# Attention kernel: the mask bias of the turned scores is written into PSUM by ScalarE instead of by an identity matmul

## The edit

The identity matmul that put the bias into a `ps_t` bank is gone, with its bf16 identity. In its place ScalarE copies `bias_c` (128x512, bf16) into the bank, right behind the exp of the head that used the bank last (`put_bias`); it waits for that exp to be done, and TensorE waits for the copy. The matmuls of the scores add onto it as before; eight small matmuls open the two banks once at the start. On ScalarE the exp now comes ahead of most other work of its slot, the taking of v and the copies of `k_first` among it. `take_k` is split: k is taken from PSUM in slot 7 and cast in slot 8 (both in slot 6 before), GpSimd's low part of k goes from slot 8 to 9. The context is taken in slot 6 instead of 5, and the output projection and residual of stages 1 and 2 go one slot later.

```diff
@@ -45,15 +45,15 @@
 
 
 AT = {
-    "pe_turn_sums": (3, 3), "dve_normalise": (3, 3), "pe_turn_ctx": 5, "act_take_ctx": 5,
-    "pe_project_out": ((9, 9), (6, 6), (6, 6)), "dve_residual": (10, 7), "dve_norm": 7, "pool_rstd": 9,
+    "pe_turn_sums": (3, 3), "dve_normalise": (3, 3), "pe_turn_ctx": 5, "act_take_ctx": 6,
+    "pe_project_out": ((9, 9), (7, 7), (7, 7)), "dve_residual": (10, 8), "dve_norm": 8, "pool_rstd": 9,
     "dve_norm_out": (11, 14, 15), "pe_hidden": (9, 10, 10, 11), "act_relu": (9, 10, 10, 11),
     "pe_ffn_out": (12, 13, 14, 14), "dve_ffn_residual": (14, 15),
     "act_max_hi": (8, 0), "dve_max_lo": (9, 1), "pe_turn_max": (10, 3), "act_take_max": (10, 3),
     "pe_weigh": (8, 0), "act_take_sums": (9, 1),
     "pool_bias": 1, "pool_hand_over": 14, "pool_bias_t": 14, "pe_count": 3, "dve_some": 3,
-    "pe_q": (4, 4), "dve_take_q": 4, "act_part_q": 5, "pool_lo_q": 6, "pe_k": (5, 5), "act_take_k": 6, "pool_lo_k": 8,
-    "act_k_first": (13, 4), "pe_v": (12, 13), "act_take_v": 1, "act_x_hi": 14, "pool_x_lo": 14,
+    "pe_q": (4, 4), "dve_take_q": 4, "act_part_q": 5, "pool_lo_q": 6, "pe_k": (5, 5), "act_take_k": 7, "act_part_k": 8, "pool_lo_k": 9,
+    "act_first_bias": (12, 13), "act_k_first": (13, 4), "pe_v": (12, 13), "act_take_v": 1, "act_x_hi": 14, "pool_x_lo": 14,
 }
 SCALE = HEAD ** -0.5
 BLOCKED = -2.0 ** 100
@@ -166,6 +166,11 @@
 def second(slot):
 
     return slot // 2 % 2
+
+
+def pair_at(slot):
+
+    return slot // 4 * 2 + slot % 2
 
 
 def head_of(slot):
@@ -214,7 +219,6 @@
         raw8 = raw32[:].bitcast(U8)[:, :, :, 0:TOKENS]
         some = sb("some", [P, TOKENS], BF16)
         bias = two("bias", [P, HALVES, TOKENS], BF16)
-        ident16 = sb("ident16", [P, P], BF16)
         bias_a = sb("bias_a", [P, HALVES, TOKENS], BF16)
         qf = sb("qf", [P, HALVES, TOKENS])
         kf = sb("kf", [P, HALVES, TOKENS])
@@ -263,7 +267,7 @@
         only_in, table_set = sem("only_in"), sem("table_set")
         late_in, last_in, ffn_in = sem("late_in"), sem("last_in"), sem("ffn_in")
         w_hi, w_lo_first, w_lo_late, x_hi, x_lo = sem("w_hi"), sem("w_lo_first"), sem("w_lo_late"), sem("x_hi"), sem("x_lo")
-        const_set, ident_set, k_cols_set = sem("const_set"), sem("ident_set"), sem("k_cols_set")
+        const_set, k_cols_set = sem("const_set"), sem("k_cols_set")
         in_ready, mask_ready = sem2("in_ready"), sem2("mask_ready")
         stack_ready = [sem2(f"stack_ready_{j}_") for j in range(BLOCKS)]
         m_ready = [sem2(f"m_ready_{j}_") for j in range(BLOCKS)]
@@ -273,6 +277,7 @@
         sums_turned, ctx_turned, o_mm = sem("sums_turned"), sem("ctx_turned"), sem("o_mm")
         hid_mm, ffn_mm = sem("hid_mm"), sem("ffn_mm")
         bias_set, bias_a_set, some_set, handed = sem("bias_set"), sem("bias_a_set"), sem("some_set"), sem("handed")
+        bias_put, t_opened = sem("bias_put"), sem("t_opened")
         q_out, k_out, v_out = sem("q_out"), sem("k_out"), sem("v_out")
         q_hi, k_hi, q_lo, k_lo, k_first_set = sem("q_hi"), sem("k_hi"), sem("q_lo"), sem("k_lo"), sem("k_first_set")
         max_set, max_hi, max_lo, m_out = sem("max_set"), sem("max_hi"), sem("max_lo"), sem("m_out")
@@ -489,16 +494,13 @@
                 if slot == 0:
                     if c.u_min == 0:
                         pe.wait_ge(signs_in, 16 * SIGNS)
-                        pe.wait_ge(ident_set, 1)
-                    reached(pe, handed, c, 1, 1)
                 if slot % BLOCK_SLOTS == 0:
                     landed(pe, m_ready[j], c, 16)
                 reached(pe, exp_done, c, HEADS, slot - 1)
                 if slot < 1:
                     reached(pe, exp_done, c, HEADS, HEADS + slot - 1, back=1)
                 if not second(slot):
-                    mm(ps_t[slot % 2][:], ident16[:], bias_c[c.p][:].rearrange("p t q -> p (t q)"), start=True, stop=False,
-                       skip_group_check=True)
+                    reached(pe, bias_put, c, PAIRS, pair_at(slot) + 1)
                 k_stack = (k_second if second(slot) else k_first)[j][c.p]
                 for k in range(HALVES):
                     last = mm(ps_t[slot % 2][:, k * TOKENS:(k + 1) * TOKENS],
@@ -632,6 +634,10 @@
                 pe.wait_ge(late_in, 16 * LATE)
 
             pe.wait_ge(const_set, CONSTS)
+            for i in range(2):
+                for q in range(4):
+                    last = mm(ps_t[i][:, q * P:(q + 1) * P], ones[:], ones[:], start=(q == 0), stop=True, skip_group_check=True)
+                last.then_inc(t_opened, 1)
             run_steps(pe, step, {1: lambda: pe.wait_ge(wo_in, 16), 4: all_of_late})
 
 
@@ -766,8 +772,6 @@
                     dve.wait_ge(w_hi, i + 1)
                     nc.vector.tensor_tensor(w[0][c][:, 1], landing(0, c), w[0][c][:, 0].bitcast(F32), ALU.subtract
                                             ).then_inc(w_lo_first, 1)
-                dve.wait_ge(ident_in, 16)
-                nc.vector.tensor_copy(ident16[:], ident[:]).then_inc(ident_set, 1)
 
             def step(e, a, b, c, d):
                 for k in range(HEADS):
@@ -809,6 +813,8 @@
                 for m in range(HALVES):
                     nc.scalar.activation(kf[:, m], ps_a[:, m * TOKENS:(m + 1) * TOKENS], ACT.Identity,
                                          bias=col(a.stage, "k")[:, m:m + 1], scale=sign[:, 0:1]).then_inc(k_out, 1)
+
+            def part_k(a):
                 reached(act, k_out, a, HALVES, HALVES)
                 copied_before(a)
                 nc.scalar.copy(k_parts[:, 0], kf[:]).then_inc(k_hi, 1)
@@ -868,6 +874,17 @@
                 nc.scalar.activation(probs[:, block_of(slot), slot % BLOCK_SLOTS], ps_t[slot % 2][:], ACT.Exp,
                                      scale=SCALE).then_inc(exp_done, 1)
 
+            def put_bias(c, slot):
+
+                reached(act, handed, c, 1, 1)
+                if c.u_min == 0 and slot < 2:
+                    act.wait_ge(t_opened, slot + 1)
+                if slot < 2:
+                    reached(act, exp_done, c, HEADS, HEADS + slot - 1, back=1)
+                else:
+                    reached(act, exp_done, c, HEADS, slot - 1)
+                nc.scalar.copy(ps_t[slot % 2][:], bias_c[c.p][:].rearrange("p t q -> p (t q)")).then_inc(bias_put, 1)
+
             def take_sums(c, half):
                 reached(act, pv_mm, c, BLOCKS, half + 1)
                 if half == 0:
@@ -892,31 +909,37 @@
                 for k in range(HEADS):
                     if d.valid and k == AT["act_take_sums"][1]:
                         take_sums(d, 1)
-                    if b.valid and k == AT["act_take_v"]:
-                        take_v(b)
                     for j, of in ((0, b), (1, c)):
                         if of.valid and k == AT["act_max_hi"][j]:
                             set_max_hi(of, j)
                     for j, of in ((0, b), (1, c)):
                         if of.valid and k == AT["act_take_max"][j]:
                             take_max(of, j)
+                    if k < LAG and c.valid:
+                        exp(c, k + FIRST_T)
+                        if second(k + FIRST_T) and k + FIRST_T + 2 < HEADS:
+                            put_bias(c, k + FIRST_T + 2)
+                    if k in AT["act_first_bias"] and b.valid:
+                        put_bias(b, AT["act_first_bias"].index(k))
+                    if k >= LAG and b.valid:
+                        exp(b, k - LAG)
+                    if b.valid and k == AT["act_take_v"]:
+                        take_v(b)
                     for j, of in ((0, a), (1, b)):
                         if of.valid and k == AT["act_k_first"][j]:
                             set_k_first(of, j)
                     if a.valid and k == AT["act_part_q"]:
                         part_q(a)
+                    if d.valid and k == AT["act_take_ctx"]:
+                        take_ctx(d)
                     if a.valid and k == AT["act_take_k"]:
                         take_k(a)
+                    if a.valid and k == AT["act_part_k"]:
+                        part_k(a)
                     if e.valid and k == AT["act_x_hi"]:
                         split_x(e)
-                    if k < LAG and c.valid:
-                        exp(c, k + FIRST_T)
-                    if k >= LAG and b.valid:
-                        exp(b, k - LAG)
                     if c.valid and k == AT["act_take_sums"][0]:
                         take_sums(c, 0)
-                    if d.valid and k == AT["act_take_ctx"]:
-                        take_ctx(d)
                     if d.valid and d.stage == 1:
                         for m2 in range(4):
                             if k == AT["act_relu"][m2]:
```

## The program it belongs to

```python
q = (xq @ Wq + bq).reshape(b, lq, h, dk).transpose(0, 2, 1, 3)
k = (xkv @ Wk + bk).reshape(b, -1, h, dk).transpose(0, 2, 1, 3)
v = (xkv @ Wv + bv).reshape(b, -1, h, dk).transpose(0, 2, 1, 3)
scores = jnp.einsum('bhqd,bhkd->bhqk', q, k) / jnp.sqrt(jnp.float32(dk))
scores = jnp.where(mask, scores, jnp.float32(-1000000000.0))
prob = jax.nn.softmax(scores, axis=-1)
out = jnp.einsum('bhqk,bhkd->bhqd', prob, v)
```

## The kernel as it stood

| | |
|---|---|
| time, median of 3 runs (range) | 768.23 us (761.42 to 769.01) |
| profiled execution, its own time | 770.43 us |
| profiled execution, span | 768.6 us |
| TensorE matmul busy | 693.6 us (90%) |
| VectorE busy | 405.4 us (53%) |
| ScalarE busy | 435.5 us (57%) |
| GpSimd busy | 260.8 us (34%) |
| identity matmuls (L500), 192 of them | 75.2 us, 392 ns each |
| turned scores (L504), 768 of them | 194.3 us |
| exp (L868), 384 of them | 223.8 us, 598 ns each |
| share of the chain of waits: TensorE, ScalarE | 75%, 9% |

### Profiler output for the unedited kernel

One profiled execution on the slowest core, in us unless ns is written; L12 is line 12 of the kernel. 1 busy time (PEld: TensorE's weight loads), 2 busy tenths in 40 slices (PEclk: granted clock), 3 DMA queues, 4 the chain that ended last, 5 costly groups with the idle time before them and its releaser, 6 DMA issues.

```text
span 768.6 us, 16594 instructions
## 1 busy us (share of the span) xinstructions
PE 693.6 (90%) x5328; PEld 571.2 (74%) x5328; DVE 405.4 (53%) x1323; ACT 435.5 (57%) x859; POOL 260.8 (34%) x289
## 2 busy tenths in 40 slices
PE   3589999998989899999999999999999999999983
PEld 2577778676767778888888888878787777777652
DVE  2266557565655754435353535352526777668522
ACT  2256667565665765555645655554545766576440
POOL 4635335323332442314040514132222554451111
PEclk9779999998999999999999999999999999999986
DMA  3555554439444534223241515141424544544010
GB/s 108 98 110 116 129 132 103 87 85 248 84 99 124 126 79 118 71 77 90 56 103 42 138 36 139 43 140 41 132 43 125 139 87 133 141 91 93 15 43 14
DMA packets 83427, 74.52 MB, mean 97 GB/s; under 512 B 16048, under 2 KB 82480, under 8 KB 83360
## 3 DMA queue, kind: packets, MB, share of 16 engines
q1 hardware_dynamic: 79968, 68.19, 37.2%
q10 hardware_dynamic: 2272, 2.95, 1.3%
q0 software_dynamic: 1120, 2.53, 1.1%
HBM read 28.69 MB, written 6.29 MB: 46 GB/s over the span
## 4 chain that ended last, share of the span: by engine, by line
PE 75%; ACT 9%; issue 6%; DVE 4%; DMA 3%; POOL 2%; SPq 1%; ACTq 0%; DVEq 0%; POOLq 0%
PE ps_a L419 13%; PE ps_o L519 12%; PE ps_s L462 10%; PE ps_t L504 9%; PE ps_d L585 7%; PE ps_d L574 7%; PE ps_d L548 4%; PE ps_t L500 4%; ACT probs L868 3%; PE ps_d L531 2%; PE ps_d L555 2%; ACT hid L882 2%; DVE qf L661 2%; DMA k_second<-k_parts 2%; PE ps_a L482 1%
## 5 line engine op out<-in xcount | busy, mean ns | idle before, releaser
L868 ACT ACTIVATE probs<-ps_t 128x512 f32<-128x512 f32 x384 | 223.8, 598 | 207.3 <-PE ps_t L504 205.5
L679 DVE CUSTOM_DVE_ANT_0 ps_s<-ps_s,bias 128x256 f32<-128x256 f32 x384 | 155.5, 447 | 154.5 <-PE ps_s L462 151.5
L673 DVE TENSOR_REDUCE mx<-ps_s 128x2 f32<-128x512 f32 x192 | 132.1, 688 | 133.0 <-PE ps_s L462 132.7
L504 PE MATMUL ps_t<-q_stack,k_first 100*128 100x256 f32 x384 | 113.7, 378 | 0.0
L519 PE MATMUL ps_o<-probs,v_c 128*32 128x256 f32 x1536 | 103.3, 415 | 0.7 <-ACT probs L868 0.7
L462 PE MATMUL ps_s<-k_second,q_stack 96*128 96x256 f32 x384 | 92.8, 324 | 7.7 <-DVE mx L679 7.7
L504 PE MATMUL ps_t<-q_stack,k_second 100*128 100x256 f32 x384 | 80.6, 292 | 15.5 <-ACT probs L868 15.5
L462 PE MATMUL ps_s<-k_first,q_stack 96*128 96x256 f32 x384 | 84.9, 304 | 5.3 <-ACT k_first L841 5.0
L997 POOL COPY bias_c<-bias_a 128x512 bf16<-128x512 bf16 x24 | 14.7, 611 | 215.6 <-issue 143.7
L462 PEld LDWEIGHTS ps_s<-k_first,q_stack 96*128 96x128 f32 x384 | 60.7, 196 | 26.8 <-issue 21.9
L504 PEld LDWEIGHTS ps_t<-q_stack,k_first 100*128 100x128 f32 x384 | 75.8, 197 | 5.0
(11 more groups left out here) (109 smaller groups left out, 1056.2 us busy)
## 6 DMA issues: line engine op xcount, KB each, us to landing
q_stack<-q_parts SPq DMA_DIRECT2D x144, 128.0 KB, 3.2
k_second<-k_parts SPq DMA_DIRECT2D x144, 128.0 KB, 3.6
x_wait<-res SPq DMA_DIRECT2D x16, 256.0 KB, 2.8
xq<-x_wait SPq DMA_DIRECT2D x16, 256.0 KB, 3.2
xkv<-in_ctx SPq DMA_DIRECT2D x16, 256.0 KB, 3.8
res<-x_wait SPq DMA_DIRECT2D x16, 256.0 KB, 2.7
raw<-in_mask SPq DMA_DIRECT2D x16, 256.0 KB, 4.2
xq<-in_x SPq DMA_DIRECT2D x16, 128.0 KB, 2.9
```

The lines of the kernel that those rows point to most:

```text
L504: last = mm(ps_t[slot % 2][:, k * TOKENS:(k + 1) * TOKENS], k_stack[0:MAX_ROWS, pair_of(slot), k * P:(k + 1) * P], q_stack[j][c.p][0:MAX_R ...
L673: nc.vector.tensor_reduce(mx[b.p][:, :, place[0], place[1], place[2]], ps_s[slot % 2][:].rearrange("p (t q) -> p t q", t=HALVES), AXIS.X, ...
L679: nc.vector.tensor_tensor_reduce(at, at, bias[b.p][:, q], 1.0, -HUGE, ALU.add, ALU.max, mx[b.p][:, q, place[0], place[1], place[2]:place[2 ...
L868: nc.scalar.activation(probs[:, block_of(slot), slot % BLOCK_SLOTS], ps_t[slot % 2][:], ACT.Exp, scale=SCALE).then_inc(exp_done, 1)
```

## Timing with the edit

The edit cost 9.4% of the run time.

The kernel after the change takes 835.8 us (median of 4 runs, 831.95 to 842.52) against 767.84 us before: a ratio of 1.0938, 95% interval 1.088 to 1.0996. It is 68 us slower, and lies 64 us above the range that was given. Executions in a slower state of the chip (one of the four with the copies put aside, two of a set of the kernel before) are left out of both.

A forecast was written before the change was run, and what follows sets the result against it. The prediction took TensorE to bound the kernel, as far as ScalarE keeps up. From 768 us it took 46 (identity matmuls) and 7 (new order), added 5 and 29 of new waits, and gave 749 us, range 729 to 772.

The forecast's parts named there:

- That TensorE bounds the kernel: Whole kernel: TensorE busy 182.5 and 195.8 of 200 us in two stretches, so time cut there shortens the end.
- 0.24 us per identity matmul: TensorE's stream: 0.47 us with the identity matmul against 0.23 us without, saved 192 times, 46 us.
- The copies priced at 111 us: ScalarE: 192 added copies, each like a 0.58 us copy of the same shape, without overlap with the exp.
- The new waits put at 34 us: TensorE's waits for ScalarE: 5 us in stage 1, 29 us in the 16 units of stages 0 and 2.
- 15 points more: ScalarE's busy share, 64% and 56% in the two stretches, was to rise by about this much.
- such bursts: ScalarE's slots of k_first and x's casts, already without a gap, where TensorE must wait, two slots ahead of the exp.
- the 1.8 us per unit: New waits counted for each of the 16 units of stages 0 and 2, 29 us in all.
- The new order's gain, 7 us: ScalarE's new order shortens waits such as 1.39 us for an exp: 0.3 us in each of 24 units.
- The counter-case: ScalarE bounds stages 0 and 2 (3.5 us new waits per unit) or k's later cast delays k_first: about 778 us.
- the 53 us that TensorE was to save: The two credits: 46 us of identity matmuls and 7 us of waits shortened by the new order.

## Review

### Why the prediction was wrong

It forecast 749 us, faster by 19; the kernel took 835.8 us, slower by 68. The main cause is the time that the copies hold ScalarE. With the new order of ScalarE's work alone, identity matmuls kept and no copies, the kernel takes 763.5 us, no more than before. With 192 copies on ScalarE added whose result nothing reads, and TensorE's work left as it was (no wait of TensorE for a copy is in its trace), it takes 830.8 us. That is 67 us, nearly all of the 68. TensorE in these two kernels (first without the copies; the spans are 763.2 and 828.8 us):

```profile
PE 683.5 (90%) x5250; PEld 563.6 (74%) x5328; DVE 421.5 (55%) x1323; ACT 438.7 (57%) x859; POOL 260.9 (34%) x289
...
PE 707.4 (85%) x5250; PEld 579.0 (70%) x5328; DVE 414.0 (50%) x1323; ACT 551.2 (67%) x1051; POOL 261.2 (32%) x289
```

Of the 66 us between the spans, TensorE stands still for 42 and is busy for 24 longer with the same matmuls; the clock lost grows by 22 us (15.6 to 38.0).

Against the sum of 749 us, the order gave some 5 us less than was counted, the copies cost 33 us more, and the matmuls taken out gave nothing where 46 us were counted: together 84 of the 87 us by which the forecast was off.

Point by point:

1. **That TensorE bounds the kernel, so that time taken out of its stream shortens the end: wrong, and the costliest step.** The prediction made it depend on ScalarE keeping up, and then credited the whole of it. As work on TensorE the size was fair: 0.24 us per identity matmul, 46 us in all. But with ScalarE loaded, taking them out is worth nothing measurable: with copies of 16 columns on ScalarE the kernel takes 789.3 us with them and 786.7 us without, and with full copies written where nothing reads them 830.8 and 829.2 us. That is 46 us less work for 2 to 3 us less time. In the pair with short copies the traces show where it went. TensorE's wait for v grows from 18.7 to 23.4 us, for VectorE's row maximum from 14.4 to 20.6, for k_first from 3.7 to 8.9, for the context from 15.5 to 17.4 (18 us together), and the clock lost from 15.8 to 36.3 us (20 us, nearly all of it while TensorE works). About 5 us are not assigned. What the removal would give with ScalarE unloaded was not run, since something must put the bias in.

2. **The copies priced at 111 us of ScalarE's time: too small, 138 us.** The prediction took 0.58 us each, without overlap with the exp. But an exp frees ScalarE 0.49 us after its start, before its own end, and with the copy waiting for it the next start comes only at 0.69 us, 0.08 us behind that end: from exp to the work behind the copy it is 1.21 us against 0.49. A copy of 16 columns still costs 0.30 us each, 58 us in all.

3. **The new waits put at 34 us: half of what the copies cost, 67 us.** ScalarE was busy for 64% and 56% of the time, and with 15 points more it seemed to have room. It has, on average, but not in the slots from k_first to the taking of v, where in the unit looked at in stage 2 it works for 9.0 us without a break. The prediction named such bursts; what failed is the 1.8 us per unit that it put on them. Measured, 58 us of ScalarE's time cost 26 us (763.5 to 789.3 us, copies of 16 columns), and 138 us cost 67 us (to 830.8 us, copies of 512): 0.44 and 0.49 us of the kernel for each microsecond.

4. **Where the waits lie was not seen.** The prediction looked at the exp, which had made TensorE wait before. In the changed kernel those waits are 3.1 us, but v is taken behind an exp and a copy and TensorE waits 31.7 us for it, and 18.5 us for the context (10.7 before). With v taken first and nothing else changed the kernel takes 803.3 us. The new order is not to blame by itself: without copies it takes 763.5 us. With copies but the old order it takes 836.5 us, with waits for the exp and the copy instead.

5. **The link exp, copy, matmul was not the cost.** With the identity matmuls gone and the copies written where no matmul needs them the kernel takes 829.2 us, and the 7 us to 835.8 us are within the intervals.

6. **The clock was left out.** Of some 40 waits of TensorE of more than 1 us in the changed kernel's trace (30 to 740 us), about 16 are followed at once by some 3.5 us at 1.2 GHz. The clock lost doubles, from 33.1 to 66.9 us. That this costs time is shown by adding work: five thrown-away matmuls in the gap ahead of the count make the kernel about 9 us faster (826.8 against 835.8 us) and cut the lost clock to 47.0 us. It does not stand for the whole loss: with copies of 512 columns and the identity matmuls kept the clock lost is only 38.0 us, and the kernel takes 830.8 us all the same.

7. **The new order's gain, 7 us, was not seen in the time**: 763.5 against 765.2 us, ratio 0.9931 to 1.0003. Its waits for the exp are gone (0.8 us against 17.1) and the clock lost is 15.6 us, but there are 10.0 us of waits for v that were not there before, those for the row maximum go from 7.7 to 14.6 us, and a unit of stage 1, from one hand-over of the bias on GpSimd to the next, takes 37.8 us in place of 36.8.

The counter-case named ScalarE as the bound, with over 60 us of new waits, and that is what happened in kind. It gave 778 us only because it still credited the 53 us that TensorE was to save.

### What to carry to other kernels

Moving work from the busiest engine to one with idle time pays only if the second engine has that time in the very slots where the first one waits for its results; read the stretches in which it works without a break, not its share of busy time. Price a moved instruction by how long it holds its queue, from the start of the one ahead to the start of the one behind, with the wait for that one's end included. And work on TensorE that falls where it would wait anyway can be free: here 46 us of it cost 2 to 3 us, and kept the clock up.

### What was not expected of the hardware

The clock fell behind short waits: behind 1.15 us without matmuls (638.4 to 639.5 us) it was 0.50 of full for some 3.5 us, and in the kernel before behind a 1.39 us wait (at 84.5 us, clock 0.5 from about 85 to 88.5 us). Most such waits are not followed by one: in the changed kernel about 16 of some 40 were, and after the wait of 1.49 us that ended at 409.4 us the clock stayed full. What tells the two apart was not found. The changed kernel with five useless matmuls more per unit took 826.8 us, and 835.8 us without them.

A copy of 16 columns, 0.17 us long, that waits for the activation just ahead of it held ScalarE for 0.30 us more, some four tenths of what one of 512 columns did (0.72 us).
